# Attention on eight cores: V as the stationary operand in column halves with a transposed output, and keys ahead of queries

### What is the reference?

```python
q = l2norm(q) * qs
k = l2norm(k) * ksc
q, k = rotary_xpos(q, k)
...
sim = jnp.einsum('bhwid,bhwjd->bhwij', bq, bk)
...
attn = jax.nn.softmax(sim, axis=-1)
out = jnp.einsum('bhwij,bhwjd->bhwid', attn, bv)
...
x = x + o @ wo
```

### What does the change do?

V becomes the stationary operand: the matmuls of two heads write the two partition halves of PSUM, with V's 64 columns of a head stationary and 128 query columns moving. The output is then transposed already, so the softmax sums must lie along the free axis: VectorE spreads their reciprocals over 64 columns a head, TensorE transposes those in the place of the output, and ScalarE copies the result to `rB`, by which VectorE multiplies the output. V has three buffers rather than two. Keys of the next tile are normalised, transposed and copied ahead of the queries: their transpose now follows the probabilities' transposes, and the queries' comes after the first half of the products with V. ScalarE's order after the probabilities becomes values, high part of the keys, weight piece, high part of the queries, spread sums.

```diff
--- before.py
+++ after.py
@@ -145,7 +145,8 @@
         qT_lo = sb("qT_lo", [P, PAIRS, P], F32R)
         kT_hi = sb("kT_hi", [P, 2, PAIRS, P], F32R)
         kT_lo = sb("kT_lo", [P, 2, PAIRS, P], F32R)
-        V = sb("V", [P, 2, INNER])
+        V = sb("V", [P, 3, INNER])
+        rB = sb("rB", [P, PAIRS, P])
         sq = sb("sq", [P, 2, INNER])
         t1 = sb("t1", [P, 2, INNER])
         t2 = sb("t2", [P, 2, INNER])
@@ -218,12 +219,13 @@
         nb = sb("nb", [P, H])
         rs = sb("rs", [P, H])
         rinv = sb("rinv", [P, H])
+        rinvs = sb("rinvs", [P, H, DH])
         with ExitStack() as actx:
             def ab(name, shape, dt=F32):
                 return sb(name, shape, dt, actx)
             Pm = ab("Pm", [P, H, 2, P])
             PT = ab("PT", [P, H, 2, P])
-            o = ab("o", [P, INNER])
+            o = ab("o", [P, PAIRS, P])
             oT_hi = ab("oT_hi", [P, PAIRS, P], F32R)
             oT_lo = ab("oT_lo", [P, PAIRS, P], F32R)
         with ExitStack() as fctx:
@@ -351,7 +353,9 @@
         a_o = sem("a_o")
         a_rinv = sem("a_rinv")
         a_on = sem("a_on")
-        a_oTp = sem("a_oTp")
+        a_rBp = sem("a_rBp")
+        a_rB = sem("a_rB")
+        a_rinvs = sem("a_rinvs")
         a_oT_hi = sem("a_oT_hi")
         a_oT_lo = sem("a_oT_lo")
         a_wo = sem("a_wo")
@@ -1229,8 +1233,8 @@
 
         def project_v(pe, l, i):
 
-            if qn(l, i) > 0:
-                pe.wait_ge(a_oT_lo, ONE + qn(l, i) - 1)
+            if qn(l, i) > 1:
+                pe.wait_ge(a_rB, qn(l, i) - (0 if i == Q0 else 1))
             if kvn(l, i):
                 pe.wait_ge(a_V, kvn(l, i))
             project(pe, psum[:, 7, :], i % 2, 2 * INNER, a_v)
@@ -1312,13 +1316,14 @@
                 last = pe.transpose(psum[:, 1, a * P:(a + 1) * P], rk[:, a * P:(a + 1) * P], ident)
             last.then_inc(a_kTp, 1)
 
-        def transpose_o(pe, l, i):
-            pe.wait_ge(a_on, qn(l, i) + 1)
+        def spread_sums(pe, l, i):
+
+            pe.wait_ge(a_rinvs, qn(l, i) + 1)
             if i + 1 < TILES:
                 pe.wait_ge(a_V, kvn(l, i) + 2)
             for a in range(PAIRS):
-                last = pe.transpose(psum[:, 7, a * P:(a + 1) * P], o[:, a * P:(a + 1) * P], ident)
-            last.then_inc(a_oTp, 1)
+                last = pe.transpose(psum[:, 7, a * P:(a + 1) * P], rinvs[:, 2 * a:2 * a + 2, :].rearrange("p h d -> p (h d)"), ident)
+            last.then_inc(a_rBp, 1)
 
         def output_bank(i):
 
@@ -1374,19 +1379,20 @@
                     pe.wait_ge(a_V, kvn(l, i) + 1)
                 for j in range(2):
                     pe.wait_ge(a_PT[2 * g + j], ONE + n + 1)
-                    for a2 in range(2):
-                        head = 4 * g + 2 * a2 + j
-                        for s in range(2):
-                            last = pe.matmul(psum[:, 2, head * DH:(head + 1) * DH], PT[:, 4 * g + 2 * j + a2, s, :],
-                                             V[:, s, head * DH:(head + 1) * DH], start=s == 0, stop=s == 1)
+                for a2 in range(2):
+                    pair = 2 * g + a2
+                    for s in range(2):
+                        tile = i - (i + s) % 2
+                        for j in range(2):
+                            head = 2 * pair + j
+                            last = pe.matmul(psum[DH * j:DH * j + DH, 2, pair * P:(pair + 1) * P], V[:, tile % 3, head * DH:(head + 1) * DH],
+                                             PT[:, 4 * g + 2 * j + a2, s, :], start=s == 0, stop=s == 1, skip_group_check=True)
                 if g == 1:
                     last.then_inc(a_o, 1)
 
             def step(i):
                 first, last = i == Q0, i == TILES - 1
                 scores(i, 0)
-                if not first:
-                    transpose_o(pe, l, i - 1)
                 if not last:
                     project_k(pe, l, i + 1)
                 scores(i, 1)
@@ -1403,10 +1409,11 @@
                         pe.matmul(psum[0:DH, 1, 0:2 * P], V[:, 0, 0:DH], V[:, 0, 0:2 * P], start=True, stop=True, skip_group_check=True)
                     group_transpose(pe, l * FG)
                 else:
-                    transpose_q(pe, l, i + 1)
+                    transpose_k(pe, l, i + 1)
                 weigh_v(i, 0)
                 if not last:
-                    transpose_k(pe, l, i + 1)
+                    transpose_q(pe, l, i + 1)
+                spread_sums(pe, l, i)
                 weigh_v(i, 1)
                 if i + 2 < TILES:
                     transpose_h(pe, l, i + 2, keys_out=i + 1)
@@ -1422,9 +1429,9 @@
         def values(act, l, i):
 
             act.wait_ge(a_v, kvn(l, i) + 1)
-            if qn(l, i) > 0:
-                act.wait_ge(a_o, qn(l, i))
-            act.activation(V[:, i % 2, :], psum[:, 7, :], ACT.Copy).then_inc(a_V, 1)
+            if qn(l, i) > 1:
+                act.wait_ge(a_o, qn(l, i) - (0 if i == Q0 else 1))
+            act.activation(V[:, i % 3, :], psum[:, 7, :], ACT.Copy).then_inc(a_V, 1)
 
         def queries_hi(act, l, i):
             act.wait_ge(a_qTp, qn(l, i) + 1)
@@ -1453,9 +1460,13 @@
 
 
 
+            def spread(i):
+                act.wait_ge(a_rBp, qn(l, i) + 1)
+                act.activation(rB[:], psum[:, 7, :].rearrange("p (a t) -> p a t", a=PAIRS), ACT.Copy).then_inc(a_rB, 1)
+
             def outputs(i):
-                act.wait_ge(a_oTp, qn(l, i) + 1)
-                act.activation(oT_hi[:], psum[:, 7, :].rearrange("p (a t) -> p a t", a=PAIRS), ACT.Copy).then_inc(a_oT_hi, 1)
+                act.wait_ge(a_on, qn(l, i) + 1)
+                act.activation(oT_hi[:], o[:], ACT.Copy).then_inc(a_oT_hi, 1)
 
             def ffn_weights_hi(piece):
                 act.wait_ge(f_raw, 32 * (l + 1))
@@ -1477,12 +1488,13 @@
                 probs(i, 0)
                 probs(i, 1)
                 if not last:
-                    queries_hi(act, l, i + 1)
+                    values(act, l, i + 1)
+                    keys_hi(act, l, i + 1)
                 if Q0 < i < Q0 + 4:
                     ffn_weights_hi(i - Q0 - 1)
                 if not last:
-                    keys_hi(act, l, i + 1)
-                    values(act, l, i + 1)
+                    queries_hi(act, l, i + 1)
+                spread(i)
                 if i + 2 < TILES:
                     shifted_hi(act, l, i + 2)
 
@@ -1541,17 +1553,20 @@
 
             def normalise(i):
                 n = qn(l, i)
+                ve.wait_ge(a_rB, n + 1)
+                ve.wait_ge(a_o, n + 1)
+                ve.tensor_tensor(o[:], psum[:, 2, :].rearrange("p (a t) -> p a t", a=PAIRS), rB[:], ALU.mult).then_inc(a_on, 1)
+
+            def sums(i):
+                n = qn(l, i)
                 ve.wait_ge(a_exp, 2 * n + 2)
                 ve.reciprocal(rinv[:], rs[:]).then_inc(a_rinv, 1)
                 ve.wait_ge(a_rinv, n + 1)
-                ve.wait_ge(a_o, n + 1)
-                ve.tensor_tensor(o[:].rearrange("p (h d) -> p h d", h=H), psum[:, 2, :].rearrange("p (h d) -> p h d", h=H),
-                                 rinv[:].unsqueeze(2).broadcast_to([P, H, DH]), ALU.mult).then_inc(a_on, 1)
+                ve.tensor_copy(rinvs[:], rinv[:].unsqueeze(2).broadcast_to([P, H, DH])).then_inc(a_rinvs, 1)
 
             def outputs(i):
                 ve.wait_ge(a_oT_hi, qn(l, i) + 1)
-                ve.tensor_tensor(oT_lo[:], psum[:, 7, :].rearrange("p (a t) -> p a t", a=PAIRS), oT_hi[:].bitcast(F32),
-                                 ALU.subtract).then_inc(a_oT_lo, 1)
+                ve.tensor_tensor(oT_lo[:], o[:], oT_hi[:].bitcast(F32), ALU.subtract).then_inc(a_oT_lo, 1)
 
             def step(i):
                 first, last = i == Q0, i == TILES - 1
@@ -1565,17 +1580,18 @@
                     group_statistics(ve, l * FG, 0)
                     group_normalise(ve, l * FG, 0)
                 else:
+                    norms(ve, l, i + 1, 1)
                     rotate(ve, l, i + 1, 0)
-                    norms(ve, l, i + 1, 1)
                 if not first:
                     attention_residual(ve, l, i - 1)
                 probs(i, 0)
                 if not last:
                     norms(ve, l, i + 1, 0)
+                sums(i)
                 probs(i, 1)
                 if not last:
+                    keys_lo(ve, l, i + 1)
                     queries_lo(ve, l, i + 1)
-                    keys_lo(ve, l, i + 1)
                 else:
                     group_scaled(ve, l * FG)
                     group_low(ve, l * FG, 0)
@@ -1647,8 +1663,8 @@
                 scale_q(gp, l, Q0)
             for i in range(Q0 + 1, TILES):
                 rotated_k(gp, l, i)
+                scaled_k(gp, l, i)
                 rotated_q(gp, l, i)
-                scaled_k(gp, l, i)
                 scale_q(gp, l, i)
                 if i > Q0 + 1:
                     ffn_weights_lo(i - Q0 - 2)
@@ -1798,7 +1814,7 @@
             pe.wait_ge(f_wlo, 3 * (l + 1))
```

(2 more changed lines are left out.)

### What does the profiler show before the change?

One profiled execution on the slowest core, in us unless ns is written; L12 is line 12 of the kernel. 1 busy time (PEld: TensorE's weight loads), 2 busy tenths in 40 slices (PEclk: granted clock), 3 DMA queues, 4 the chain that ended last, 5 costly groups with the idle time before them and its releaser, 6 DMA issues.

```text
span 403.7 us, 6518 instructions; the slowest of 8 cores (396.8 to 403.7 us)
## 1 busy us (share of the span) xinstructions
PE 358.2 (89%) x2346; PEld 299.9 (74%) x2346; DVE 286.2 (71%) x810; ACT 211.0 (52%) x468; POOL 177.3 (44%) x153
## 2 busy tenths in 40 slices
PE   7787779799996996899999899899899999899982
PEld 4575547568675874688898788788689899699872
DVE  3677867557868476669778766787768877865674
ACT  1578458167351121458678647335458668643340
POOL 2213564255385178164685503015366686402030
PEclk9989989899996599699999999999899999999995
DMA  7900006000000000400000340023000000000001
GB/s 174 309 4 1 0 2 208 0 2 0 2 0 0 2 1 0 190 31 2 2 2 19 121 167 15 1 71 149 2 0 2 2 1 22 2 1 15 0 2 65
DMA packets 4902, 16.02 MB, mean 40 GB/s; under 512 B 646, under 2 KB 2054, under 8 KB 4358
## 3 DMA queue, kind: packets, MB, share of 16 engines
q1 hardware_dynamic: 4870, 15.60, 11.5%
HBM read 14.29 MB, written 0.66 MB: 37 GB/s over the span
## 4 chain that ended last, share of the span: by engine, by line
PE 54%; DVE 22%; ACT 9%; issue 7%; POOL 4%; DMA 2%; SPq 1%; POOLq 0%; DVEq 0%; ACTq 0%
PE psum L1380 9%; PE psum L389 8%; PE psum L391 7%; PE psum L390 7%; PE psum L1367 4%; PE psum L1354 4%; DVE cacc L858 4%; PE psum L563 2%; DVE gg L1844 2%; ACT ggT_hi L1815 2%; DMA stage<-w_in 2%; PE psum L552 2%; DVE ggT_lo L1850 1%; PE psum L1312 1%; DVE Pm L1528 1%
## 5 line engine op out<-in xcount | busy, mean ns | idle before, releaser
L1445 ACT ACTIVATE Pm<-Pm,nb,s8q 128x256 f32<-128x256 f32 x80 | 47.1, 590 | 18.4 <-DVE nb L1533 18.4
L1380 PE MATMUL psum<-V,PT 128*128 128x64 f32 x320 | 37.7, 272 | 0.0
L1380 PEld LDWEIGHTS psum<-V,PT 128*128 128x128 f32 x320 | 37.1, 192 | 0.0
L1600 POOL TENSOR_TENSOR t<-t 128x512 f32<-128x512 f32 x11 | 14.2, 1289 | 42.8 <-DVE t L1293 42.8
L389 PE MATMUL psum<-hnT_hi,w_hi 128*128 128x384 f32 (+3 forms) x88 | 28.5, 324 | 2.4 <-DVE hnT_lo L1726 2.4
L858 DVE SCALAR_TENSOR_TENSOR cacc<-convx,msm,cacc 128x256 f32<-128x256 f32 x36 | 27.6, 770 | 3.5 <-ACT cacc L679 2.6
L1528 DVE CUSTOM_DVE_ANT_0 Pm<-psum,mask_sets 128x256 f32<-128x256 f32 x80 | 29.1, 420 | 0.0
L389 PE MATMUL psum<-wqkv_hi,hT_hi 128*128 128x512 f32 x64 | 28.6, 446 | 0.4 <-DVE kT_lo L1510 0.4
L1815 ACT ACTIVATE ggT_hi<-gg 128x384 fp32r<-128x384 f32 (+3 forms) x24 | 11.3, 471 | 32.0 <-DVE gg L1844 32.0
L441 PE MATMUL psum<-idle_data,ones 128*64 128x256 f32 x98 | 25.2, 413 | 2.6 <-DVE ones L1027 2.5
L390 PE MATMUL psum<-hnT_lo,w_hi 128*128 128x384 f32 (+3 forms) x88 | 27.2, 309 | 0.0
(11 more groups left out here) (243 smaller groups left out, 1151.2 us busy)
## 6 DMA issues: line engine op xcount, KB each, us to landing
stage<-wqkv SPq DMA_DIRECT2D x2, 1536.0 KB, 7.9
stage<-w SPq DMA_DIRECT2D x2, 1386.0 KB, 5.8
tab<-rot SPq DMA_DIRECT2D x2, 768.0 KB, 11.0
stage<-w SPq DMA_DIRECT2D x2, 768.0 KB, 7.5
stage<-w_in SPq DMA_DIRECT2D x2, 612.0 KB, 7.8
xin<-x_in SPq DMA_DIRECT2D x4, 256.0 KB, 10.0
stage<-wo SPq DMA_DIRECT2D x2, 512.0 KB, 9.2
stage<-w_out SPq DMA_DIRECT2D x1, 512.0 KB, 10.1
```

What stands on the lines that cost most here:

```text
L1380: last = pe.matmul(psum[:, 2, head * DH:(head + 1) * DH], PT[:, 4 * g + 2 * j + a2, s, :], V[:, s, head * DH:(head + 1) * DH], start=s == ...
L1445: last = act.activation(Pm[:, at, :, :], Pm[:, at, :, :], ACT.Exp, bias=nb[:, head:head + 1], scale=s8q[:, head:head + 1], accum_out=rs[:, ...
```

### How fast was the old version?

| what | value |
|---|---|
| median of 3 runs | 407.0 us (405.73 to 408.53) |
| profiled execution | 405.52 us |
| its span, slowest core | 403.7 us |
| busy shares of the span | PE 89%, PEld 74%, DVE 71%, ACT 52%, POOL 44% |
| probabilities times V, L1380, 320 matmuls | 37.7 us busy, 8.6% of the chain that ended last |
| transposes of the probabilities, L1367 | 20.1 us busy, 4.2% of the chain |

### What happened to the run time?

Faster: a run takes 0.85% less time than it did.

The changed kernel takes 404.69 us (median of 8 runs) against 407.73 us for the kernel before in the same job. The ratio is 0.9915, with a 95% interval of 0.9885 to 0.9944: faster by 0.85%, some 3.5 us, where 8 us had been forecast. Ratios here are taken over fast executions alone and medians over all of them; in a slow one, such as the 419.44 us among these 8, the cores of one die show a lower clock than the others. The kernel before was timed anew beside each group of runs (407.73, 408.33 and 408.59 us), so runs are compared by their ratios to it.

The account below looks back on a forecast made before the run. TensorE was taken to bound the attention steps; per layer 1.3 us (first), 3 x 0.6 us (middle) and 1.5 us (last) make 4.6 us, two layers 9 us, less new waits about 8 us: 399.5 us, range 394 to 408.

Parts of the forecast that it names:

- the 9.2 summed: Attention steps of both layers: 4.6 us saved per layer, given as 9 us for two, before deducting new waits.
- allowance for new waits: Whole kernel: some new waits deducted from the two layers' 9 us, leaving a gain of about 8 us.
- the products with V would shrink from 3.46 us to about 2.0 us a step: Attention step on TensorE: 32 instructions in overlapping column halves cost about 16 x 126 ns, saving near 1.4 us a step.
- the load of 128 stationary columns: Products with V before the change: this load, not the 64 moving columns, sets the pitch of about 108 ns an instruction.
- 126 ns an instruction: Changed products with V: halved from fp32 matmuls with 64 stationary, 256 moving columns at 252 ns; without overlap 4.0 us.
- the transpose of the spread sums replaces the output's transpose one for one: Attention step on TensorE: spread-sum transposes take the place of the output's, one for one; no extra cost counted.
- the scaled keys, needed earlier, would just be ready: Attention step on GpSimd: scaled keys (1.04 us) come earlier and should just be ready.
- the 3.6 forecast: Middle steps: 3 x 0.6 us gained per layer, in two layers, the next scores waiting for the queries' low part.
- ScalarE's copies and the queries' low part set the next scores: End of steps with a weight piece: ScalarE's copies, then VectorE's 0.69 us, start scores near 209.3 rather than 209.9.
- The gain of 1.5 us in each layer's last step: Last attention step of each layer: 1.5 us gained, with its shorter output path.
- shorter output path: Last step of each layer: the path is shorter, counted within that step's 1.5 us gain.
- 2.6 forecast: First attention step of each layer: about 1.3 us gained per layer, in two layers.

### Why was the prediction right on the products and wrong on the gain?

From the first scores on the change gained 3.35 us instead of the 9.2 summed (about 8 after an allowance for new waits). In a full step, which is a layer's second or third, 1.42 us were saved on the products, and new work and a new wait behind the softmax exponentials took back 0.99 us. In a layer's last step a wait took back all of it, and a lower clock of TensorE cost some 0.7 us more.

- **That the products with V would shrink from 3.46 us to about 2.0 us a step was right, partly by luck.** They took 2 x 1.02 = 2.04 us. That two column halves work at the same time was shown by running one half after the other: 1.51 us a half step instead of 1.02, and the kernel at 414.39 us. The Trainium skill, "TensorEngine Tiling (Array Packing)", section Tiling Modes, says that different tiles can load weights and multiply in parallel; the trace agrees, with two instructions starting 7 ns apart. But the forecast took the load of 128 stationary columns for what sets the pace, and 126 ns an instruction behind the change. Within one column half the instructions started 109 ns apart, against 112 ns in the kernel before, so the narrower load made an instruction hardly shorter and the overlap did nearly all of it. Eight pairs at 109 ns are 0.87 us; the other 0.15 us of a half step lie at its beginning and end, which the forecast had left out. The two errors cancel.

- **That the transpose of the spread sums replaces the output's transpose one for one failed.** They are alike in number but not in place. The output's transpose sat at the head of a step, ahead of exponentials that end 8.76 us after the scores began, before and after; without it the last of the probabilities' transposes began 0.08 us earlier. The spread sums' transposes sit behind the exponentials and take 0.53 us of TensorE's tail, its work behind the probabilities' transposes. With three of the four dropped, the second and third steps fell from 14.34 to 14.07 us.

- **That the scaled keys, needed earlier, would just be ready failed by 0.29 us in a full step and 0.54 us in layer 1's first step.** The chain of a step now runs over GpSimd's power (1.68 us) and product (1.05 us). With the power replaced by a multiplication that wait was gone and the second and third steps were 14.08 and 14.07 us.

- **The main cause in the middle steps, in one sum.** In a full step 1.42 us were saved on the products; 0.53 us went to the spread transposes, 0.37 us to a later start of the tail (mostly the wait of 0.29 us for the keys; the first transpose behind the probabilities' starts 10.19 us after the scores instead of 9.82), and 0.09 us, the remainder, to the starts of the groups. That leaves 0.43 us, and 14.76 us became 14.33. The three middle steps of the two layers gave 2.12 us of the 3.6 forecast.

- **That ScalarE's copies and the queries' low part set the next scores was wrong for the second and third steps and right for the fourth.** The forecast start was 14.2 us after the last scores. In the third step the low part ended 0.36 us before the scores, so it wasn't what they waited for. In the fourth step the scores started 0.10 us after it, and the step took 14.20 us in the changed kernel as in the runs with fewer spread transposes and without the power. With both of these costs cut, the second and third steps stopped at 14.08 and 14.07 us, and TensorE was idle for 1.11 us at the end of the fourth until that low part was done. The first step, which has no weight piece on ScalarE, showed no such floor: in layer 1, at a clock of 1.00, it fell from 13.97 to 12.89 us with both cut. The Trainium skill, "TensorEngine Tiling (Array Packing)", section Performance Considerations, warns that tiling speeds up TensorE but not the copies out of PSUM. This case agrees in part: copies are the floor, but the one that makes the difference is the weight piece (1.38 or 1.50 us), which doesn't come out of PSUM.

- **The gain of 1.5 us in each layer's last step failed: 0.03 and -0.22 us were measured.** This is more than half of the missing 5.9 us (9.2 us summed before the allowance of about 1 us for new waits, 3.35 us measured). The shorter output path, which the forecast named, came through: in layer 0 the stretch from the first feed-forward matmul to the next layer's first scores fell from 45.65 to 44.66 us. What failed is the saving on the products. ScalarE handled the spread sums ahead of the feed-forward input, so TensorE, done with the products, waited 1.23 us for that input, and the feed-forward part started 14.95 us after the scores instead of 14.77. With the spread copy placed behind that input it began 1.03 us sooner.

- **The forecast had no term for TensorE's clock, and that cost about 0.7 us.** In the last step it fell to 0.50 for 3.41 us on four cores in layer 0 and on three in layer 1, where it had stayed at 1.00 before: layer 0's last step and feed-forward part took 61.15 us on the four and 59.62 us on the others, layer 1's 60.65 and 59.14. In the means over eight cores that is 0.76 and 0.56 us. At the start of layer 1 it went the other way: the clock had fallen on all cores before, and fell on three after (15.02 us against 13.97 on the others), which gave 0.65 us back. So of the 1.42 us that the two layers' first steps gave, of 2.6 forecast, about half is the clock.

- **The column halves alone earned nothing in this kernel.** With V in column halves but queries first, the kernel took 408.24 us, ratio 0.9995, with TensorE waiting 0.7 us a step for the scaled keys; about 1 us of what was lost is again the clock. The order of keys and queries on the old products wasn't tried.

### What carries over to other kernels?

When a step has a wait in its middle, price each piece of work by the side of that wait on which it stands: work moved from ahead of it to behind it is a new cost even if its count is the same. When one engine's stretch is shortened, list what the others must have ready at its new, earlier end, one arrival time for each operand, in the last step of a loop as well, where a helper put in the common order may stand ahead of the next stage's input.

### What of the hardware was not expected

- An fp32 product with 64 stationary and 128 moving columns started 109 ns after its neighbour in the same column half, and one with 128 stationary and 64 moving columns 112 ns after its neighbour. With the two column halves in turn, two of the first kind started every 109 ns. The 126 ns worked out from the filler matmuls was too much.

- GpSimd's power on 128x8 elements took 1.67 us, and a multiplication in its place 0.20 us.

- VectorE's copy that spreads the sums (128x512) took 1.37 us at the median in the changed kernel, where GpSimd's addition for the queries (1.27 us) ran beside it, and 0.43 us in a layer's last step, where no such addition ran, and in all steps with the power replaced by a multiplication, where the addition had all but ended before. The second half of the products didn't wait for it: the copy of their operand behind it ended at 209.38, and they started at 209.95, behind the spread transposes.

- The granted clock differed between cores that did the same work in the same execution. From the first scores of layer 0's last step on, core 7 and core 4 of the changed kernel were alike for 4.74 us, with TensorE busy for 2.86 and 2.87 us; then the clock of core 7 fell and that of core 4 did not, and the last step with the feed-forward part took 61.16 and 59.63 us. Core 7, then core 4 (the granted clock is the third figure from the end):

```profile
225.66:230.40 4.74, 2.86 (x34) 2.69 (x35) 4.11 (x21) 2.51 (x8) 2.75 (x1) 1.00 0.01 3
230.40:233.80 3.40, 3.40 (x13) 2.03 (x12) 2.32 (x16) 2.91 (x10) 0.85 (x1) 0.50 0.92 278
```

```profile
222.77:227.51 4.74, 2.87 (x34) 2.69 (x35) 4.11 (x21) 2.52 (x8) 2.75 (x1) 1.00 0.21 52
227.51:230.91 3.40, 3.40 (x21) 2.06 (x19) 2.32 (x16) 3.38 (x11) 0.85 (x1) 1.00 0.94 395
```

  1.00 is the level of 2.4 GHz and 0.50 that of 1.2 GHz. In the kernel before, the clock was 1.00 on all cores in these stretches, and TensorE on core 7 was busy for 3.33 of the first 4.74 us. In the first step of layer 1 it went the other way: 0.69 in its first 2.4 us on core 7 before, 1.00 after. What decides between the two on cores that do the same work stayed open; the price was 1.5 us in that stretch, more than the 1.04 us gained in a layer's three middle steps.
